# Cross attention and a channel-mix layer on eight cores: token-only loads, norms turned on TensorE, all products in plain fp32

**Profile.** The page is one execution under the profiler, slowest core; times in us unless marked ns, Lnnn a source line. Parts: engine busy times, 40 slices in busy tenths (PEclk is TensorE's granted clock), DMA queues, the critical chain, the costliest instruction groups (busy, mean ns, idle before and its releaser), DMA issues.

```text
span 65.1 us, 1301 instructions; the slowest of 8 cores (59.7 to 65.1 us)
## 1 busy us (share of the span) xinstructions
PE 53.1 (82%) x303; PEld 43.9 (67%) x304; DVE 42.1 (65%) x121; ACT 30.3 (47%) x76; POOL 31.3 (48%) x51
## 2 busy tenths in 40 slices
PE   0999914999589999998999999997979999994000
PEld 0334904988378899685896789995859899983000
DVE  2320337033888389999849918989695999998400
ACT  0912073346115365036959907965929569600000
POOL 4959248904329887562200770887910525207000
PEclk9999998569999999999655579999999999999955
DMA  0678889899960000000000000000000000044491
GB/s 0 174 244 117 244 227 110 160 351 266 341 237 20 10 0 5 0 0 5 0 0 0 0 0 0 10 0 5 0 0 0 0 0 0 0 161 161 154 152 26
DMA packets 2895, 5.17 MB, mean 80 GB/s; under 512 B 379, under 2 KB 635, under 8 KB 2888
## 3 DMA queue, kind: packets, MB, share of 16 engines
q1 hardware_dynamic: 2824, 5.09, 30.3%
q0 software_dynamic: 64, 0.00, 0.1%
HBM read 4.04 MB, written 1.05 MB: 78 GB/s over the span
## 4 chain that ended last, share of the span: by engine, by line
PE 46%; DMA 17%; DVE 9%; issue 8%; SPq 6%; POOL 4%; DVEq 2%; ACT 1%; POOLq 0%; ACTq 0%
DMA x<-x_tok 17%; PE bank L825 11%; PE bank L778 7%; PE bank L711 5%; PE bank L713 4%; PE bank L712 4%; PE bank L794 4%; PE bank L808 3%; PE bank L741 3%; POOL rstd L254 3%; DVE xn L556 2%; DVE x L535 2%; PE bank L776 1%; DVEq L58 1%; PE bank L786 1%
## 5 line engine op out<-in xcount | busy, mean ns | idle before, releaser
L270 POOL TENSOR_TENSOR mix_r_lo<-mix_r,mix_r_hi 128x512 fp32r<-128x512 f32 x3 | 3.8, 1275 | 10.2 <-ACT mix_r_hi L387 5.4
L485 DVE BATCH_NORM_STATS2 bn<-x 128x6 f32<-128x256 f32 x8 | 3.0, 418 | 7.2 <-DMA x<-x_tok 7.1
L825 PE MATMUL bank<-mix_k,w 128*128 128x256 f32 x24 | 7.2, 464 | 0.1
L825 PEld LDWEIGHTS bank<-mix_k,w 128*128 128x128 f32 x24 | 5.5, 237 | 1.3 <-issue 0.4
L778 PE MATMUL bank<-yp,xp 128*128 128x77 f32 x32 | 6.2, 323 | 0.0
L869 PE MATMUL bank<-zeros 128*128 128x512 bf16 x10 | 4.4, 626 | 1.7 <-POOL zeros L211 1.7
L236 POOL TENSOR_TENSOR mv<-ve,half 128x2 f32<-128x2 f32 x4 | 3.0, 739 | 4.6 <-DVE ve L496 4.6
L778 PEld LDWEIGHTS bank<-yp,xp 128*128 128x128 f32 x32 | 4.9, 218 | 0.4
L382 ACT ACTIVATE mix_k<-bank,cols 128x256 f32<-128x256 f32 x8 | 3.4, 471 | 3.2 <-PE bank L808 3.2
L225 POOL TENSOR_TENSOR xT_lo<-xT,xT_hi 128x512 fp32r<-128x512 f32 x3 | 3.8, 1270 | 2.1 <-DVE ve L496 2.1
L276 POOL TENSOR_TENSOR k_lo<-k_act,k_hi 128x512 fp32r<-128x512 f32 x3 | 3.9, 1297 | 1.9 <-DVE k_act L580 1.9
(11 more groups left out here) (110 smaller groups left out, 149.5 us busy)
## 6 DMA issues: line engine op xcount, KB each, us to landing
w<-w_in SPq DMA_DIRECT2D x4, 256.0 KB, 10.3
xT<-x_feat SPq DMA_DIRECT2D x4, 256.0 KB, 9.2
x<-x_tok SPq DMA_DIRECT2D x4, 256.0 KB, 10.7
out<-xp SPq DMA_DIRECT2D x3, 256.0 KB, 3.5
yT<-y_feat SPq DMA_DIRECT2D x1, 308.0 KB, 7.0
y<-y_tok SPq DMA_DIRECT2D x1, 308.0 KB
w_nat<-w_rows SPq DMA_DIRECT2D x1, 256.0 KB, 6.0
out<-xp SPq DMA_DIRECT2D x2, 128.0 KB, 3.5
```

Of the source, the lines that this page charges most:

```text
L825: i = pe.matmul(o, w[:, WK, c, q], mix[K_][:, b, c], start=(c == 0), stop=(c == C - 1))
```

**Old kernel.**

| | before |
|---|---|
| times of 3 runs | 67.49, 68.02, 68.26 us, median 68.02 us |
| profiled execution: span of the slowest core | 65.1 us (the others 59.7 to 64.2 us) |
| busy: TensorE, VectorE, ScalarE, GpSimd | 53.1, 42.1, 30.3, 31.3 us |
| read from HBM, written | 4.04 MB, 1.05 MB |
| last product begins | 59.03 us |

**Reference program.**

```python
def _layernorm(x, axis=-1, eps=1e-05): ...      # (x - mean) / sqrt(var + eps)

# x: (32, 256, 256)  ctx y: (32, 77, 256)
x_proj = relu(einsum('bxd,ed->bxe', layernorm(x), W) + b)
y_proj = relu(einsum('byd,ed->bye', y, W) + b)
scores = einsum('bxd,byd->bxy', x_proj, y_proj)
att = softmax(where(y_mask[:, None, :], -inf, scores))
x = x + einsum('bxy,byd->bxd', att, y)

z = layernorm(x)
z_prev = concatenate([zeros, z[:, :-1, :]], axis=1)
xr = mu_r * z + (1.0 - mu_r) * z_prev
xk = mu_k * z + (1.0 - mu_k) * z_prev
r = sigmoid(einsum('btc,dc->btd', xr, W_r))
k_act = square(relu(einsum('btc,dc->btd', xk, W_k)))
x = x + r * einsum('btc,dc->btd', k_act, W_v)
```

**Patch.** x is loaded by token only; the loads are dense (each batch contiguous) and stand in a new order, with the vectors behind the keys in one transfer; the rows of W are no longer loaded. Each token tile is normed first and turned on TensorE, then ScalarE copies it out of PSUM for the projection; bias goes in with the ReLU. The product of six rows, the halves and their subtractions are gone: all lists of split products are empty, so that `passes` is never called, and W_v is halved once in fp32. The mask row covers both tiles of a batch in one matmul. All engines have new step lists, and the PSUM roles are new; batches finish in the order 0, 2, 1, 3. GpSimd keeps the powers and three residual sums.

```diff
-PLAIN_K, PLAIN_R = (0, 2, 3), ()
-SPLIT_NORM = (0, 2)
+SPLIT_X, SPLIT_K, SPLIT_R, SPLIT_V = (), (), (), ()
...
-            sp.dma_start(w[:, XP], w_in[XP]).then_inc(w_loaded[XP], 16)
-            sp.dma_start(xT[:, 0], x_feat[0]).then_inc(xT_loaded[0], 16)
-            sp.dma_start(x[:, tiles(0)], x_tok[:, tiles(0)]).then_inc(x_loaded[0], 16)
-            sp.dma_start(w_nat[:, :, :], w_rows).then_inc(w_nat_loaded, 16)
...
+            sp.dma_start(x[:, tiles(0)], x_tok[0]).then_inc(x0_loaded, 16)
+            sp.dma_start(w[:, XP], w_in[XP]).then_inc(wx_loaded, 16)
+            sp.dma_start(yT_cols[:, :], y_feat).then_inc(yT_loaded, 16)
+            sp.dma_start(x[:, tiles(1)], x_tok[1]).then_inc(x1_loaded, 16)
+            sp.dma_start(x[:, tiles(2)], x_tok[2]).then_inc(x2_loaded, 16)
             sp.dma_start(y[:, :, :], y_tok).then_inc(y_loaded, 16)
...
+            sp.dma_start(x[:, tiles(3)], x_tok[3]).then_inc(x3_loaded, 16)
+            sp.dma_start(w[:, WK], w_in[WK]).then_inc(wk_loaded, 16)
+            sp.dma_start(w[:, WR], w_in[WR]).then_inc(wr_loaded, 16)
+            sp.dma_start(w[:, WV], w_in[WV]).then_inc(wv_loaded, 16)
...
+                return pool.tensor_tensor(rstd1[:, q], ve1[:, q], neg_half[:, :], ALU.pow)
...
+            def copy_xT(b):
+                return act.activation(xT[:, b], by_chunk(xT_bank[b]), ACT.Copy)
+
+            def relu_x(b, e):
+                return act.activation(xp[:, e, b * L:(b + 1) * L], by_chunk(u_bank[b])[:, e], ACT.Relu,
+                                      bias=cols[:, BIAS, e:e + 1])
...
+            act.dma_start(mask_u8[:, :], mask).then_inc(mask_loaded, 16)
+            act.wait_ge(xT_done, 2)
+            copy_xT(0).then_inc(xT_ready, 1)
...
+            def norm1(b, t):
+                g = TB * b + t
+                return dve.tensor_scalar(xn1[:, g, :], x[:, g, :], mv1[:, g, 0:1], rstd1[:, g:g + 1], ALU.subtract, ALU.mult)
...
+            dve.wait_ge(x0_loaded, 16)
+            stats1(0, 0).then_inc(bn1_ready, 1)
+            stats1(0, 1).then_inc(bn1_ready, 1)
+            dve.wait_ge(bn1_ready, 1)
+            moments1(0, 0).then_inc(mv1_ready, 1)
+            dve.wait_ge(bn1_ready, 2)
+            moments1(0, 1).then_inc(mv1_ready, 1)
+            dve.wait_ge(mv1_ready, 2)
+            add_eps1(0).then_inc(ve1_ready, 1)
+            dve.wait_ge(mask_loaded, 16)
+            prepare_mask().then_inc(mask_ready, 1)
+            dve.wait_ge(rstd1_ready, 1)
+            shift1_of(0).then_inc(shift1_ready, 1)
+            norm1(0, 1).then_inc(xn1_ready_dve, 1)
+            norm1(0, 0).then_inc(xn1_ready_dve, 1)
...
+            dve.wait_ge(wv_loaded, 16)
+            halve_value_weight().then_inc(wv_half_ready, 1)
+            dve.wait_ge(sc_done, 1)
+            greatest(0).then_inc(max_ready, 1)
...
+            def turn_x(b, t):
+                for c in range(C):
+                    i = pe.transpose(by_chunk(xT_bank[b])[:, c, t * P:(t + 1) * P], xn1[:, TB * b + t, c * P:(c + 1) * P], ident[:, :])
+                return i
...
+            def channel_kv(b, t):
+                o, q = kv_bank[b][t][:, 0:D], slice(t * P, (t + 1) * P)
+                if b in SPLIT_V:
+                    return passes(o, lambda c: k_hi[:, b, c, q], lambda c: k_lo[:, b, c, q],
+                                  lambda c: w_hi[:, WV, c], lambda c: w_lo[:, WV, c])
+                for c in range(C):
+                    i = pe.matmul(o, k_act[:, b, c, q], w_half[:, c], start=(c == 0), stop=(c == C - 1))
+                return i
...
+            def mask_scores(b):
+                row = mask_row[:, b * K:(b + 1) * K].unsqueeze(1).to_broadcast([1, TB, K])
+                return pe.matmul(sc_bank[b][:, 0:TB * K], ones[:, :], row, start=True, stop=False)
...
+            pe.wait_ge(mask_ready, 1)
+            pe.wait_ge(ones_ready, 1)
+            mask_scores(2)
+            pe.wait_ge(wx_loaded, 16)
+            pe.wait_ge(yT_loaded, 16)
+            project_keys(0).then_inc(yp_done, 1)
+            pe.wait_ge(xn1_ready_dve, 1)
+            turn_x(0, 1).then_inc(xT_done, 1)
+            pe.wait_ge(xn1_ready_dve, 2)
+            turn_x(0, 0).then_inc(xT_done, 1)
+            project_keys(1).then_inc(yp_done, 1)
+            pe.wait_ge(xT_ready, 1)
+            project_x(0).then_inc(u_done, 1)
+            pe.wait_ge(yp_ready, 1)
+            mask_scores(1)
+            pe.wait_ge(xn1_ready_dve, 3)
+            turn_x(1, 0).then_inc(xT_done, 1)
+            mask_scores(0)
+            pe.wait_ge(xn1_ready_act, 1)
+            turn_x(1, 1).then_inc(xT_done, 1)
+            pe.wait_ge(xn1_ready_dve, 4)
+            turn_x(2, 1).then_inc(xT_done, 1)
+            pe.wait_ge(xn1_ready_dve, 5)
+            turn_x(2, 0).then_inc(xT_done, 1)
+            pe.wait_ge(xp_ready_act, 2)
+            scores(0).then_inc(sc_done, 1)
+            pe.wait_ge(xT_ready, 2)
+            project_x(2).then_inc(u_done, 1)
+            pe.wait_ge(xT_ready, 3)
+            project_x(1).then_inc(u_done, 1)
+            pe.wait_ge(prob_ready, 1)
+            turn_prob(0, 1).then_inc(probT_done, 1)
+            pe.wait_ge(prob_ready, 2)
+            turn_prob(0, 0).then_inc(probT_done, 1)
+            pe.wait_ge(xp_ready_act, 3)
+            scores(2).then_inc(sc_done, 1)
+            pe.wait_ge(probT_ready_act, 1)
+            pe.wait_ge(y_loaded, 16)
+            attend(0).then_inc(attn_done, 1)
+            pe.wait_ge(xn1_ready_dve, 6)
+            turn_x(3, 0).then_inc(xT_done, 1)
+            turn_x(3, 1).then_inc(xT_done, 1)
+            scores(1).then_inc(sc_done, 1)
+            pe.wait_ge(prob_ready, 4)
+            pe.wait_ge(x1_ready, 2)
+            turn_prob(2, 1).then_inc(probT_done, 1)
+            turn_prob(2, 0).then_inc(probT_done, 1)
+            pe.wait_ge(xT_ready, 4)
+            project_x(3).then_inc(u_done, 1)
+            pe.wait_ge(probT_ready_dve, 1)
+            attend(2).then_inc(attn_done, 1)
+            pe.wait_ge(prob_ready, 6)
+            pe.wait_ge(xn2_ready_dve, 1)
+            turn_z(0, 0).then_inc(zT_done, 1)
+            pe.wait_ge(xn2_ready_dve, 2)
+            turn_z(0, 1).then_inc(zT_done, 1)
+            pe.wait_ge(xp_ready_act, 5)
+            turn_prob(1, 0).then_inc(probT_done, 1)
+            turn_prob(1, 1).then_inc(probT_done, 1)
+            mask_scores(3)
+            scores(3).then_inc(sc_done, 1)
+            pe.wait_ge(probT_ready_dve, 2)
+            attend(1).then_inc(attn_done, 1)
+            pe.wait_ge(mix_ready, 2)
+            pe.wait_ge(wk_loaded, 16)
+            channel_k(0).then_inc(k_done, 1)
+            pe.wait_ge(xn2_ready_dve, 3)
+            turn_z(2, 0).then_inc(zT_done, 1)
+            pe.wait_ge(xn2_ready_act, 1)
+            turn_z(2, 1).then_inc(zT_done, 1)
+            turn_prob(3, 0).then_inc(probT_done, 1)
+            turn_prob(3, 1).then_inc(probT_done, 1)
+            pe.wait_ge(wr_loaded, 16)
+            pe.wait_ge(x1_ready, 6)
+            channel_r(0).then_inc(r_done, 1)
+            pe.wait_ge(probT_ready_dve, 3)
+            attend(3).then_inc(attn_done, 1)
+            pe.wait_ge(k_act_ready_dve, 1)
+            channel_kv(0, 0).then_inc(kv_done, 1)
+            pe.wait_ge(mix_ready, 7)
+            pe.wait_ge(th_ready, 1)
+            channel_k(2).then_inc(k_done, 1)
+            pe.wait_ge(x1_ready, 8)
+            pe.wait_ge(xn2_ready_act, 2)
+            turn_z(1, 1).then_inc(zT_done, 1)
+            channel_kv(0, 1).then_inc(kv_done, 1)
+            pe.wait_ge(xn2_ready_act, 3)
+            turn_z(1, 0).then_inc(zT_done, 1)
+            pe.wait_ge(mix_ready, 8)
+            pe.wait_ge(relu_ready_act, 2)
+            channel_r(2).then_inc(r_done, 1)
+            pe.wait_ge(xn2_ready_dve, 4)
+            turn_z(3, 1).then_inc(zT_done, 1)
+            pe.wait_ge(xn2_ready_dve, 5)
+            turn_z(3, 0).then_inc(zT_done, 1)
+            channel_kv(2, 0).then_inc(kv_done, 1)
+            channel_kv(2, 1).then_inc(kv_done, 1)
+            pe.wait_ge(mix_ready, 12)
+            channel_k(1).then_inc(k_done, 1)
+            pe.wait_ge(gated_ready, 4)
+            channel_r(1).then_inc(r_done, 1)
+            pe.wait_ge(mix_ready, 16)
+            channel_k(3).then_inc(k_done, 1)
+            pe.wait_ge(th_ready, 3)
+            channel_kv(1, 0).then_inc(kv_done, 1)
+            channel_kv(1, 1).then_inc(kv_done, 1)
+            pe.wait_ge(relu_ready_dve, 1)
+            channel_r(3).then_inc(r_done, 1)
+            pe.wait_ge(gated_ready, 6)
+            channel_kv(3, 0).then_inc(kv_done, 1)
+            channel_kv(3, 1).then_inc(kv_done, 1)
```

More of the change, by code:

```diff
@@ L126, in build_program @@
[L126 to L135, removed]
@@ L171, in build_program, with by_chunk @@
[L171 to L176, removed]
+        def by_chunk(b):
+            return b[:, :].rearrange("p (c l) -> p c l", c=C)
@@ new lines, in build_program @@
+        x0_loaded = sem("x0_loaded")
+        wx_loaded = sem("wx_loaded")
```

(199 more changed lines are left out.)

996 lines of the change are left out of this document (353 added, 643 removed).

**After the run.** Faster: a run takes 12.2% less time than it did.

The changed kernel takes 59.6 us (median; 59.0 to 60.2) against 67.9 us before: ratio 0.878, 95% interval 0.867 to 0.889, 8.3 us less. The profiled execution took 59.01 us with a span of 57.5 us.

What follows compares the result with a forecast made beforehand. The prediction took TensorE to bound the kernel from the first scores on, and the loads before that. Its sum: 68.0 - 5.3 + 2.0 = 64.7 us, less 0.7 us for shorter waits: 64.0 us, range 60.8 to 67.0.

Steps and rivals of the forecast that it cites:

- the start: Up to the first scores: fewer loads and the token tile first bring them from 18.3 to near 13 us, 5.3 us gained.
- the middle: From the first scores on: about 2 us of added TensorE work, waits an estimated 0.7 us shorter.
- the tail: Behind the last product: claimed to stay as it was, with no term in the sum.
- 0.7 us less waiting: Waits between stages: somewhat shorter likelier than longer, as fewer rounding passes stand ahead of the products; estimated 0.7 us less.
- the price of TensorE's work: TensorE products: plain 0.43 us, split 0.36 us (three passes of 0.12 us); engine total grows by about 1.5 us.
- a lump of 1.3 us: TensorE work removed: fillers and mask rows together, an estimated 1.3 us.
- The half clock: TensorE's one stretch at half clock after the first scores: claimed to stay about as long.
- the other side: Second stage: gaps bring half clock back, or VectorE waits; gain eaten up, 69.5 us. Slower by over 1%: 0.07.
- VectorE's wait for the last weight: VectorE's fixed order: it waits for the last weight before the first maximum; named as a risk, without its own size.
- 52 products at 0.07 us: TensorE: plain costs 0.07 us more for each of the 52 products that were split, 3.8 us added.
- 10 us more at half clock: Second stage: a plain product takes twice as long there, so 10 us more of it gives 69.5 us.

**Why the prediction was wrong.**

**Main cause.** Most of the gain is memory traffic, above all at the start. With the dropped loads, the old layout of x and of the output and the late stores put back into the changed kernel, its computation untouched, it took 66.2 us: 6.6 us of the 8.3 us were gone. The 1.3 MB of dropped loads alone cost 2.2 us (61.8 us), the old layout alone 2.8 us (62.4 us). At the old traffic the new computation is worth 1.3 us (66.2 us, 65.5 to 67.1, against 67.5 us, 65.3 to 68.1, of the kernel before on the same chip, so that even this is not clear of the scatter). The reverse, the kernel before with the new traffic, was not run; its projection needs the feature-major x, so that without the new computation 1 MB of those loads could not go. Plain fp32 instead of rounded halves, put into the second stage of the kernel before, brought no gain that shows in the time: 68.0 us against 67.3 us. The tail got 1.1 us shorter, but four of eight cores then ran much of the middle at half clock. The 16 split products of the first stage were not tested by themselves.

**Which steps failed.** Against the forecast of 4.0 us less, the start gave 1.6 us less than forecast, the middle 1.6 us more and the tail, put at nothing without a reason, 2.3 us more; the other 2.0 us lie between the median core of the two profiles and the timed slowest core. So the tail is the largest term that failed, and a start of the right kind was mis-sized.

**The start: right mechanism, size 5.3 us against 3.7 us.** The prediction said that the dropped loads and the token tile in first place bring the first scores from 18.3 to 13 us. They came at 14.7 us in the median. The first token tile was usable at 4.12 us on the slowest core, as thought, but TensorE waited until 7.96 us for the keys, which the prediction had left out of its chain, and the clock then fell to its lower level. On the four cores that got the keys by 7.6 us and ran them at full speed the first scores came at 13.0 to 14.4 us, on the four others at 15.1 to 15.6 us: keys 0.8 us later, scores 1.7 us later. Further, the prediction gave the layout of x nothing. With the same bytes in the old layout, where partitions stand 8 KB apart instead of 2 KB, the first tile on the slowest core was usable at 7.69 us and its first scores came at 19.2 us. The Trainium skill, "DMA: Bandwidth & Descriptors", section "Latency and other measured facts", advises to lay tiles out contiguously where the step between rows in HBM is a large power of two. This case agrees in direction, with 2.8 us; the page's numbers are of copies with steps of 512 KiB and more, and the runs here don't show why the step matters. At equal traffic the new chain at the start (norm, turn, copy, project) is no faster: 19.6 us to the first scores against 18.4 us, with the token tile first in the queue in one and the weights first in the other.

**The middle: 1.3 us more was forecast, 0.3 us less was measured.** The prediction put 2.0 us more TensorE work between the first scores and the end and 0.7 us less waiting. The waiting was right: TensorE's idle time there fell from 1.5 to 0.7 us. The work grew by only 0.5 us, so the price of TensorE's work was the step that failed. A plain product at 0.43 us was right. A split product was taken from the inside of a block, three passes of 0.12 us; but the first pass of a block takes 0.21 us and more, and a block of four products 1.50 to 1.66 us, so that a plain block (1.73 us) costs 0.07 to 0.2 us more and not 0.28 us; for the 36 products of the second stage that is 1.5 us instead of 2.5 us. With the second stage plain in the kernel before, and cores at full clock, the stretch from first scores to last product stayed at 38.9 us (39.0), as 1.2 us of idle time on TensorE fell away with the halves. The mask rows were one part of a lump of 1.3 us: two mask matmuls and two tiles of scores took 1.47 us for each batch, after 0.85 us plus one row of 0.17 us, of which three of four stand ahead of the stretch. One mask row for each batch, put into the kernel before, shortened the stretch from 39.0 to 37.6 us in the median of the cores at full clock.

**The tail: "stays" was wrong by 2.3 us.** It fell from 5.4 to 3.2 us. Holding back one 256 KB store, so that 512 KB left together at the end, did nothing (3.3 us). The old layout alone gave 3.4 us. All 1 MB in the last microseconds in the old layout, with the dropped loads back as well, gave 4.2 us, so 1.0 us is traffic. Another 0.7 us is the order of the last steps: the last store was issued 1.9 us behind the last product before, and 1.2 us after; the last residual sum ended 1.5 us behind it before, and 1.1 us after. From that issue to the end it was 3.3 us before (2.7 to 4.0 us on single cores), 2.0 us after and 2.9 us with the traffic put back, which leaves about 0.5 us not settled. The kernel before had a way to a shorter tail without new traffic: with its second stage plain the first stores left over 4 us ahead of the last product's end, and the tail was 4.3 us.

**The half clock: "stays about as long" was wrong.** Of the eight profiled cores of before one ran seven microseconds of the middle at the lower clock, and it was the slowest. Its windows (busy per engine with instructions, TensorE first; then granted clock, DMA share, GB/s), and the second one for core 7:

```profile
28.00:31.00 3.00, 2.67 (x19) 1.92 (x17) 2.81 (x10) 1.32 (x4) 1.63 (x4) 1.00 0.01 3
31.00:38.00 7.00, 6.91 (x24) 5.65 (x25) 5.31 (x17) 5.60 (x18) 1.93 (x3) 0.52 0.00 0
```

```profile
31.00:38.00 7.00, 6.58 (x40) 5.23 (x40) 6.07 (x21) 6.33 (x20) 1.99 (x2) 1.00 0.00 0
```

Both are near 7 us busy, but 24 instructions ran in one and 40 in the other; the middle took 41.0 against 39.0 us. That this is usual shows in the other 14 executions of that kernel: in 12 of them at least one core has a mean clock of 0.88 to 0.91, where the slowest core of this profile has 0.90; in the four of the changed kernel no core is under 0.96. In the kernel before with a plain second stage four of eight cores fell to the lower level and needed 42.0 to 45.2 us in the middle; on one of them TensorE had just waited 2.13 us for the norms of the second batch. In the changed kernel none did, nor with the dropped loads, the old layout or the held store put back alone. With all the old traffic one core did. The Trainium skill, "TensorE: Matmul & The Clock Gate", section "HAM oscillation — how this bites in real kernels", describes waits for DMA that let the clock fall before the next piece of work. On the core with the wait of 2.13 us the trace has the same order of events, though there TensorE waited for rows of norms from GpSimd: clock 1.00 before, 0.51 in the 8 us after it. On the slowest core of the kernel before the fall at 31 us came with TensorE 2.67 us of 3 us busy, so idle time alone doesn't explain every fall; what sets those off was not settled. The forecast had the half-clock stretch stay in the new kernel and counted more of it as a threat, while what happened was that the old kernel's stretch went away.

**The sum.** Start 3.7, tail 2.3 and middle 0.3 us make 6.3 us on the median core of the two profiled executions. Over all executions with spans on record the median core gained 7.0 us (63.7 to 56.6) and the slowest 7.7 us (65.8 to 58.1), so the profiled execution of before was a light one; up to 0.6 us more can be the chip, as the kernel before took 67.9, 67.3 and 67.5 us in three sets of runs. A forecast from the one profiled core, with the tail and the clock taken as given, could not find this part. The possibility named for the other side, that waits in the second stage bring the half clock back and make 69.5 us, didn't come: no core fell in the middle. Nor did VectorE's wait for the last weight cost anything, as the loads ended by 14 us and VectorE came to that weight at 15.5 us or later. Two sums of the forecast are off by themselves: 52 products at 0.07 us are 3.6 us and not 3.8 us, and 10 us more at half clock lose 5 us, which makes 69.0 us of 64.0 and not 69.5 us.

**What to carry to other kernels.**

When a change cuts loads, or brings them sooner, count the products behind the wait as well: here keys that came 0.8 us later put the first scores off by 1.7 us, as the products behind them ran at half speed. Look at all cores and at several executions before you give the spread of the cores a cause: in one execution of each kernel it was 1.9 and 0.7 us, in the median of all 1.5 us in both. Don't put the tail at nothing: add up when each store is issued and how long the last one takes. Price a matmul by whole blocks, from the start of one block to that of the next, and not by the inside of a run; count small matmuls of another type between large ones too. And follow every operand of the first product, not only the one that the change moves.

**Unexpected in the hardware.**

- The step between partitions in HBM, 8 KB against 2 KB, each with runs of 2 KB, moved the first load from 4.12 to 7.69 us on the slowest cores of the two kernels, and from 3.8 to 5.1 us to 5.5 to 8.0 us over all eight.
- One bf16 mask row ahead of each fp32 tile: 1.47 us a batch; one for two tiles: 1.22 us.
- Products behind a late load ran at half speed on four of eight cores of the changed kernel (four instructions of the keys in 1.8 to 2.4 us instead of 1.3 us), on two of them without a fall in the granted clock on record.
- The first pass of a split block took 0.21 us, the next ones 0.12 us.
- A wait of 2.13 us on TensorE was followed by about 13 us at the lower clock, in which TensorE was almost always busy.
